# Router of a mixture-of-experts layer: list products that read in steps of four bytes, and the first two gathers issued earlier in the program

**Profile.** One profiled execution on the slowest core, in us unless ns is written; L12 is line 12 of the kernel. 1 busy time (PEld: TensorE's weight loads), 2 busy tenths in 40 slices (PEclk: granted clock), 3 DMA queues, 4 the chain that ended last, 5 costly groups with the idle time before them and its releaser, 6 DMA issues. The chain is left out here.

```text
span 2929.7 us, 53328 instructions
## 1 busy us (share of the span) xinstructions
PE 2594.6 (89%) x17322; PEld 1893.6 (65%) x17323; DVE 1551.6 (53%) x3325; ACT 1258.8 (43%) x4594; POOL 865.3 (30%) x862
## 2 busy tenths in 40 slices
PE   5989878898988997999999999888988958999998
PEld 3555554454447885667776777644444427999998
DVE  5565656666664333454455445557767774333332
ACT  3343435656653222433243333446656643333332
POOL 2343432433332220221122112232322302333333
PEclk8989889999999998999999999989999977999999
DMA  4000000000000001000000000040000034777775
GB/s 170 0 0 0 0 12 22 11 11 21 11 1 1 0 0 33 1 0 0 0 0 0 0 0 0 4 150 16 8 8 16 0 119 142 198 197 198 197 198 146
DMA packets 75389, 138.50 MB, mean 47 GB/s; under 512 B 18656, under 2 KB 49120, under 8 KB 74816
## 3 DMA queue, kind: packets, MB, share of 16 engines
q1 hardware_dynamic: 59520, 110.42, 11.3%
q0 software_dynamic: 15808, 27.30, 5.0%
HBM read 119.74 MB, written 17.96 MB: 47 GB/s over the span
## 5 line engine op out<-in xcount | busy, mean ns | idle before, releaser
L648 ACT ACTIVATE l1a_probs<-l1a_score,l1a_negmax 128x144 f32<-128x144 f32 x512 | 187.1, 383 | 336.0 <-DVE l1a_negmax L783 336.0
L1529 PE MATMUL tile_h<-tile_rowsT,x_res 128*128 128x128 f32 x2272 | 266.4, 276 | 1.3 <-DVE tile_rowsT L1577 1.3
L1529 PEld LDWEIGHTS tile_h<-tile_rowsT,x_res 128*128 128x128 f32 x2272 | 260.9, 193 | 1.9 <-issue 1.9
L400 POOL TENSOR_TENSOR l1x_probs<-l1x_probs,l1x_rinv 128x512 f32<-128x512 f32 x128 | 133.1, 1040 | 301.6 <-DVE l1x_rinv L797 301.6
L1566 ACT ACTIVATE tile_hid_high<-tile_h 128x512 fp32r<-128x512 f32 x142 | 84.8, 597 | 319.3 <-PE tile_h L1529 319.3
L648 ACT ACTIVATE l1x_probs<-l1x_score,l1x_negmax 128x128 f32<-128x128 f32 x512 | 180.5, 375 | 93.2 <-DVE l1x_negmax L783 93.2
L648 ACT ACTIVATE l0x_probs<-l0x_score,l0x_negmax 128x128 f32<-128x128 f32 x512 | 180.5, 375 | 90.2 <-DVE l0x_negmax L783 90.0
L398 POOL TENSOR_TENSOR l1a_mem_probs<-l1a_probs,l1a_rinv 128x64 f32<-128x64 f32 x128 | 37.4, 292 | 612.2 <-DVE l1a_rinv L799 612.0
L400 POOL TENSOR_TENSOR l0x_probs<-l0x_probs,l0x_rinv 128x512 f32<-128x512 f32 x128 | 132.4, 1039 | 280.1 <-DVE l0x_rinv L799 280.1
L1496 POOL DMA_INDIRECT out<-tile_res,moe_put x71 | 113.0, 1592 | 270.6 <-DVE tile_res L1597 267.7
L1542 PE MATMUL tile_y<-moe_w_high,tile_hid_high 128*128 x568 | 166.2, 293 | 0.0
(11 more groups left out here) (314 smaller groups left out, 7041.1 us busy)
## 6 DMA issues: line engine op xcount, KB each, us to landing
x_res<-in_moe_w SPq DMA_DIRECT2D x71, 1024.0 KB, 5.2
moe_w<-in_moe_w POOLq DMA_DIRECT2D x8, 1024.0 KB, 18.1
l0x_ctx<-in_ctx SPq DMA_DIRECT2D x8, 512.0 KB, 3.9
l1x_ctx<-in_ctx SPq DMA_DIRECT2D x8, 512.0 KB, 4.0
out<-x_res SPq DMA_DIRECT2D x1, 4096.0 KB, 13.7
moe_table<-route_xn SPq DMA_DIRECT2D x1, 4096.0 KB, 15.5
x_res<-in_x SPq DMA_DIRECT2D x1, 3584.0 KB, 16.4
l0x_mask_words<-in_key_mask SPq DMA_DIRECT2D x8, 256.0 KB, 4.1
```

The costliest lines, as they stand in the source:

```text
L400: nc.gpsimd.tensor_tensor(own, own, by.broadcast_to([P, UH, P]), ALU.mult).then_inc(normed, 1)
L648: nc.scalar.activation(probs[:, s % held, n, :], score[s % ring][:, n, 0:keys], ACT.Exp, bias=negmax[:, s % held, n:n + 1], accum_out=rsum ...
L1529: mm = nc.tensor.matmul(h_ps[half][:, f * P:(f + 1) * P], w1[:, k % 2, c, at:at + P], rowsT[:, k % 2, c, :], start=(c == 0), stop=(c == DC ...
```

**Starting point.**

| | before |
|---|---|
| device time, median of 3 runs | 2937.31 us (2933.57 to 2941.28) |
| profiled execution | 2931.5 us, span 2929.7 us |
| mean granted TensorE clock | 0.961 |
| TensorE busy | 2594.6 us (89%) |
| VectorE busy | 1551.6 us (53%) |
| ScalarE busy | 1258.8 us (43%) |
| GpSimd busy | 865.3 us (30%) |

**Task.**

```python
E, F_DIM, TOPK = 8, 1024, 2
probs = softmax(x @ router_w.T)          # per token, over 8 experts
two experts per token by probability, with shares that sum to 1
y[token] += share * expert_scale[e] * (silu(x @ w1[e].T) @ w2[e].T)   # for both experts
```

**Patch.** The matrices that are compared are laid out with the eight blocks of a batch as four pairs (`m`) of two (`n`): the index within a pair is innermost, then comes the place or the tile, and the pair number is outermost. The constant `tile_no16` shrinks from eight copies per number to two. The buffer `rows` of the gathers moves into space of `core.x` that is free by then, and the first two gathers are issued in the router's block, on GpSimd, behind a semaphore `rows_listed` that VectorE raises when `take` is written.

```diff
+        rows = core.x[:].rearrange("p b d -> p (b d)")[:, 2 * DC * HID:2 * (DC * HID + ROW)].rearrange("p (k c) -> p k c", k=2)
+        loaded = [sem(f"rows_loaded{i}") for i in range(2)]
+
+        def gather(pool, t):
+            pool.indirect_dma_start(rows[:, t % 2, :], None, table, bass.IndirectOffsetOnAxis(take[:, t:t + 1], 0)).then_inc(loaded[t % 2], 16)
...
-            is_place = words[:, marks[0]:marks[1]].bitcast(BF16).rearrange("p (r t n) -> p r t n", r=4, n=BATCH)
-            is_tile = words[:, marks[1]:marks[2]].bitcast(BF16).rearrange("p (j a t n) -> p j a t n", a=2, t=TILES, n=BATCH)
-            same = words[:, marks[2]:marks[3]].bitcast(BF16).rearrange("p (r t n) -> p r t n", r=2, n=BATCH)
+            is_place = words[:, marks[0]:marks[1]].bitcast(BF16).rearrange("p (r m t n) -> p r m t n", r=4, m=BATCH // 2, n=2)
+            is_tile = words[:, marks[1]:marks[2]].bitcast(BF16).rearrange("p (j a m t n) -> p j a m t n", a=2, m=BATCH // 2, t=TILES, n=2)
+            same = words[:, marks[2]:marks[3]].bitcast(BF16).rearrange("p (r m t n) -> p r m t n", r=2, m=BATCH // 2, n=2)
...
             @block.gpsimd
             def _(pool):
                 loads.wait(pool)
+                pool.wait_ge(out_set, 32)
+                pool.wait_ge(rows_set, 16)
+                pool.wait_ge(shares_set, 16)
+                pool.wait_ge(rows_listed, 1)
+                gather(pool, 0)
+                gather(pool, 1)
...
-                    mm = nc.tensor.matmul(list_ps[:], is_place[:, j % 4, :, at], is_tile[:, j, :, :, at], start=(n == 0), stop=(n == blocks - 1))
+                    mm = nc.tensor.matmul(list_ps[:], is_place[:, j % 4, at // 2, :, at % 2], is_tile[:, j, :, at // 2, :, at % 2], start=(n == 0), stop=(n == blocks - 1))
...
-                    nc.scalar.activation(is_tile[:, j, 0, :, :], same[:, j % 2, :, :], ACT.Copy, scale=w["row_no"][:]).then_inc(rows_marked, 1)
+                    nc.scalar.activation(is_tile[:, j, 0, :, :, :], same[:, j % 2, :, :, :], ACT.Copy, scale=w["row_no"][:]).then_inc(rows_marked, 1)
...
-                    size = [P, TILES, BATCH]
-                    v.tensor_tensor(same[:, j % 2, :, :], w["tile_no16"][:, 0:TILES, :], place_of(1, j).broadcast_to(size), ALU.is_equal).then_inc(same_ready, 1)
-                    v.tensor_tensor(is_place[:, j % 4, :, :], w["tile_no16"][:], place_of(0, j).broadcast_to([P, P, BATCH]), ALU.is_equal).then_inc(is_place_ready, 1)
+                    size, full = [P, BATCH // 2, TILES, 2], [P, BATCH // 2, P, 2]
+                    v.tensor_tensor(same[:, j % 2, :, :, :], w["tile_no16"][:, 0:TILES, :].unsqueeze(1).broadcast_to(size), place_of(1, j).broadcast_to(size), ALU.is_equal).then_inc(same_ready, 1)
+                    v.tensor_tensor(is_place[:, j % 4, :, :, :], w["tile_no16"][:].unsqueeze(1).broadcast_to(full), place_of(0, j).broadcast_to(full), ALU.is_equal).then_inc(is_place_ready, 1)
...
-                v.tensor_scalar(take[:], listed, 0.0, None, ALU.max)
+                v.tensor_scalar(take[:], listed, 0.0, None, ALU.max).then_inc(rows_listed, 1)
...
-    c["tile_no16"] = np.tile(np.arange(P)[:, None], (P, 1, BATCH)).astype(mybir.dt.np(BF16))
+    c["tile_no16"] = np.tile(np.arange(P)[:, None], (P, 1, 2)).astype(mybir.dt.np(BF16))
```

More of the change, by code:

```diff
@@ L1171, in moe_blocks @@
             rows_set, shares_set, rstd_ready, far_ready = sem("rows_set"), sem("shares_set"), sem("rstd_ready"), sem("far_ready")
+            rows_listed = sem("rows_listed")
             is_place_ready, same_ready, list_added = sem("is_place_ready"), sem("same_ready"), sem("list_added")
@@ L1177, in place_of @@
             def place_of(a, j):
-                return place[:, a, :, :].rearrange("p k b -> p (k b)")[:, j * BATCH:(j + 1) * BATCH].unsqueeze(1)
+                return place[:, a, :, :].rearrange("p k b -> p (k b)")[:, j * BATCH:(j + 1) * BATCH].rearrange("p (m n) -> p m n", n=2).unsqueeze(2)
             @block.sync
@@ L1415, in _ @@
                         dve.wait_ge(rows_marked, j - 1)
-                    size = [P, TILES, BATCH]
-                    v.tensor_tensor(same[:, j % 2, :, :], w["tile_no16"][:, 0:TILES, :], place_of(1, j).broadcast_to(size), ALU.is_equal).then_inc(same_ready, 1)
-                    v.tensor_tensor(is_place[:, j % 4, :, :], w["tile_no16"][:], place_of(0, j).broadcast_to([P, P, BATCH]), ALU.is_equal).then_inc(is_place_ready, 1)
+                    size, full = [P, BATCH // 2, TILES, 2], [P, BATCH // 2, P, 2]
+                    v.tensor_tensor(same[:, j % 2, :, :, :], w["tile_no16"][:, 0:TILES, :].unsqueeze(1).broadcast_to(size), place_of(1, j).broadcast_to(size), ALU.is_equal).then_inc(same_ready, 1)
+                    v.tensor_tensor(is_place[:, j % 4, :, :, :], w["tile_no16"][:].unsqueeze(1).broadcast_to(full), place_of(0, j).broadcast_to(full), ALU.is_equal).then_inc(is_place_ready, 1)
                     dve.wait_ge(same_ready, j + 1)
-                    v.tensor_tensor(is_tile[:, j, 1, :, :], same[:, j % 2, :, :], w["block_no16"][:, j * BATCH:(j + 1) * BATCH].unsqueeze(1).broadcast_to(size),
+                    v.tensor_tensor(is_tile[:, j, 1, :, :, :], same[:, j % 2, :, :, :],
+                                    w["block_no16"][:, j * BATCH:(j + 1) * BATCH].rearrange("p (m n) -> p m n", n=2).unsqueeze(2).broadcast_to(size),
                                     ALU.mult).then_inc(far_ready, 1)
@@ L1447, in moe_blocks @@
             share, picked = tsb("share", [P, 2]), tsb("picked", [P, 2, EXPERTS])
-            rows, rowsT = tsb("rows", [P, 2, ROW]), tsb("rowsT", [P, 2, DC, P])
+            rowsT = tsb("rowsT", [P, 2, DC, P])
             hid = tsb("hid", [P, 2, HALF])
@@ L1454, in moe_blocks @@
             y_ps = [tpsum(f"y{i}", [P, D]) for i in range(2)]
-            loaded = [sem(f"rows_loaded{i}") for i in range(2)]
             stored = [sem(f"rows_stored{i}") for i in range(2)]
@@ L1487, in _ @@
             def _(pool):
-                def gather(t):
-                    wait(pool, share_ready, t - 1)
-                    pool.indirect_dma_start(rows[:, t % 2, :], None, table, bass.IndirectOffsetOnAxis(take[:, t:t + 1], 0)).then_inc(loaded[t % 2], 16)
                 def add_rows(t):
@@ L1496, in add_rows @@
                     pool.indirect_dma_start(sums, bass.IndirectOffsetOnAxis(put[:, t:t + 1], 0), res[:, t % 2, :], None, compute_op=ALU.add).then_inc(stored[t % 2], 16)
-                gather(0)
-                gather(1)
-                pool.wait_ge(out_set, 32)
                 for t in range(TILES):
                     if t + 2 < TILES:
-                        gather(t + 2)
+                        pool.wait_ge(share_ready, t + 1)
+                        gather(pool, t + 2)
                     if t:
```

**Outcome.** Run time stayed within half a per cent, down by 0.35%.

| | before | after |
|---|---|---|
| median, 10 runs each | 2938.94 us (2932.25 to 2941.78) | 2927.56 us (2924.92 to 2931.33) |
| ratio, 95% interval | | 0.9965 [0.9956, 0.9975] |
| profiled execution, span | 2931.5 us, 2929.7 us | 2926.21 us, 2924.4 us |
| first comparison to the end, traces | 509.83 us | 503.33 us |

By the ratio the kernel became 0.35% faster (10 us; 7 to 13 us by the interval). The two profiled executions differ by 5.3 us only. VectorE's first comparison for the list starts at 2419.87 and 2421.07 us, so 1.2 us lie ahead of everything that the change touches; from there on the changed one is 6.5 us shorter.

What follows compares the result with a forecast made beforehand. TensorE was taken to limit the router's tail, ahead of 71 tiles in which it does not rest. 2937.3 - 5.7 (list) - 0.4 (gathers) = 2931.2 us, range 2926 to 2937.5.

Steps and rivals of the forecast that it cites:

- The main cause: Router's tail: TensorE's 64 list products are slowed by the step of 16 bytes; pairs bring the list 5.7 us earlier.
- VectorE's pace would rule: Router's tail, with pairs: a product falls below 0.17 us, so VectorE's 1.35 us a batch sets the time.
- The rival about weight loads: List products: the weight load ahead of each sets its pace; only about 1 us won, 2936 us; no chance given.
- The way to a slower kernel: List comparisons: runs of two elements halve VectorE's pace, batches take 2.5 us, the time ends at 2940.5 us.
- The step on the gathers: From `take` to the first gather, 1.14 us: the meeting of the engines leaves this path, 0.4 us off.
- touches nothing else that is on that path: The 71 tiles at the end: only the router's tail gets shorter, and its loss comes straight off the end.
- the point: Whole kernel: the forecast time of 2931.2 us, 0.2% less, within a range of 2926 to 2937.5.

**Why the prediction was right or wrong.**

**The main cause stood.** What made the kernel faster is the layout in pairs: it brought 6.2 us of the 7.1 us that the terms of the traces add up to, while the early gathers lost 1.5 us and moved buffers won 2.4 us. The forecast said that TensorE, not VectorE, held up the router's tail, that the excess came from reading every eighth bf16, and that with pairs VectorE's pace would rule. That is what happened: eight products went from 2.1 to 1.1 us, VectorE's wait for the last of them from 5.70 to 0.16 us, and the list came 6.2 us earlier (12.03 us after VectorE's first comparison for it instead of 18.25). With the layout in pairs and the gathers as before, the list also came after 12.03 us; with the gathers moved and the layout as before, after 18.23. The forecast had 5.7 us: it allowed 1.7 us from the end of VectorE's last batch to the list, and it took 1.28.

**The rival about weight loads fell.** With the weights left in steps of 16 bytes and only the streamed matrix in pairs, eight products took 1.14 us. It is the streamed operand whose step cost the time. The Trainium skill, page "SBUF — State Buffer", section "Door 1: The DMA port swizzle", says that accesses within one 16-byte line run at full rate and that each step to a new line costs. The traces agree for the streamed operand: at steps of 16 bytes a product took 0.26 us, at steps of four bytes 1.1 / 8 = 0.14 us. For the weights they show next to no such price: 1.14 us for eight products against 1.11.

**VectorE kept its pace.** The way to a slower kernel was that runs of two elements halve it. The two comparisons took 0.45 and 0.69 us before and after. The Trainium skill, page "VectorE: DVE Perf Modes", section "What auto-detection actually checks", makes the mode of two packed elements hang on 16-bit tensors with a step of one, which a pair still has; the trace of the change agrees. A step of one within a pair was not enough where the constant kept eight copies and its pairs lay 16 bytes apart: there the first comparison took 0.67 us.

**The step on the gathers failed.** The forecast took 0.4 us off for the earlier gathers and said that the meeting of the engines at the end of the block "fits beside the 2.82 us that the first takes to land". The first gather did start 0.26 us sooner after the start of `take`, the list of rows to gather (1.08 us instead of 1.34). But GpSimd's drain at the end of the block went from 49 ns to 4105 ns and ended 0.12 us after the second gather had landed, so TensorE started 5.71 us after `take` instead of 4.20: 1.5 us lost. With the gathers moved alone the same 5.71 us appeared, and the kernel was no faster than before (ratio 1.0007 [0.9998, 1.0016]). One early gather alone would hardly have won either: it landed at 2437.76 us, and with the same 0.12 us to the end of the drain and 0.28 us from there to TensorE's start the transposes would begin 4.3 us after `take`. That is an estimate from the trace of the change and was not tried.

**One term was missing.** The forecast said that the change "touches nothing else that is on that path", the one through the 71 tiles. But taking the rows' buffer out moved the other buffers of the tiles, and the 24 output products of each tile went from 2.87 to 2.83 us: 461.74 to 459.38 us over 71 tiles. With an empty buffer of the same size in the old place they took 461.74 us again. Which buffer matters, and why, stays open.

**The sum.** By the traces 6.2 - 1.5 + 2.4 = 7.1 us, against 6.1 forecast: the errors of the terms, 0.5 us on the list, -1.9 on the gathers and 2.4 on the tiles, nearly cancelled, so it is luck that the sum came this near. The two traces of each kernel bear the sum out: from the first comparison to the end they average 510.62 us before and 503.30 after, 7.3 us less. The medians fell by 11.4 us, to 2927.56 us, inside the range of 2926 to 2937.5 but 3.6 us below the point. The ratio of 0.9965 [0.9956, 0.9975] lies beyond the 0.3% that was given a chance of 0.18 only, though its interval takes in 0.3%. Measured a second time, the same kernel had 0.9975 [0.9961, 0.9988], which is 7.3 us in 2937. What stays open is up to some 4 us of the first measurement. And the partial changes, measured on another chip than this second time, came out about 0.1% slower than their terms: pairs alone 0.9988 where the terms give 0.9979, gathers alone 1.0007 for 0.9997, the whole change with the buffer's old space left empty 0.9992 for 0.9984. Neither shows as a stretch of a trace: between the eight traces the time ahead of the first comparison varied from 2416.9 to 2426.5 us, and the first tile by up to 1.6 us with the rise of the clock.

**What to carry to other kernels.**

When a small product takes much longer than its columns ask for, look at the step with which TensorE reads the streamed operand: an index that is innermost for VectorE's sake can be dear in the reader. Here pairs of bf16 served both: VectorE's comparisons kept their time, and eight products fell from 2.1 to 1.1 us. Before a DMA is issued ahead of a point where all engines meet, see in the trace what that engine's drain then waits for; a transfer that only one engine needs can hold up all of them. And after a buffer has moved, compare the steady part of the kernel as well: here 34 ns a tile were worth 2.4 us, more than the deliberate second half of the change cost.

**What the runs showed of the hardware.**

- A bf16 product of 142 columns took 0.26 us with the streamed operand read in steps of 16 bytes and 0.14 us in steps of four, at a granted clock of 0.50. The weights' step changed eight products by 0.03 us.
- GpSimd's drain at the end of a block lasted 4.05 to 4.11 us in each of the five traces with two indirect gathers in flight, and 49 ns in the three without. In all five it ended 0.12 us after the second gather had landed (2439.27 and 2439.14 us in the kernel after).
- Output products with the same operands in size and order took 2.83 or 2.87 us for 24, by where the second block's buffers lay; the granted clock was 1.00 in both.
- A comparison of 568 bf16 took 0.67 instead of 0.45 us when its constant was read as pairs 16 bytes apart.
- TensorE's clock, at 0.50 all through the list, came back to 1.00 between 4.0 us (first trace of before) and 7.4 us (second) after the first transposes of the second block.
